# The left sides of the first copied rotation: from the doubled table in four copies, or straight from the projections' table in eight

### What is the reference?

```python
x = (emb - bn_mean) * rsqrt(bn_var + BN_EPS) * bn_weight + bn_bias
V0 = x.reshape(B, 40, 8)
A = relu(relu(V0.mean(-1) @ se_w1.T) @ se_w2.T)
Vse = V0 * A[:, :, None]
def bilinear(V):
    t = einsum('bfe,de->bfd', V, w_bl)
    return t[:, PAIR_I] * V[:, PAIR_J]
p = concatenate([bilinear(Vse), bilinear(V0)], axis=1)
h = relu(p.reshape(B, -1) @ d_w1.T + d_b1)      # 12480 -> 1024
h = relu(h @ d_w2.T + d_b2)                     # 1024 -> 512
out = sigmoid(h @ d_w3.T + d_b3)
```

### Which lines change?

The left sides of rotation 1 are read straight from `t_tab`. A turned group is there in two pieces, the fields from c on and the first c fields, so each of the four copies becomes two: of 56 and of 8 partitions. The eight are issued ahead of the four that fill `t_twice`, and the whole sequence starts when three tiles of weights are rounded, not four. The counts that VectorE waits for in the slots follow. Nothing else differs.

```diff
-COPIES_AT = 4
+COPIES_AT = 3
...
-    LEFT_DMAS = 4
+    FIRST_COPIED = shifted[0]
+
+    def left_dmas(rotation):
+        return 8 if rotation == FIRST_COPIED else 4
...
-        return 16 * LEFT_DMAS * (at // LEFT_RING + 1)
+        return 16 * sum(left_dmas(r) for r in shifted[at % LEFT_RING:at + 1:LEFT_RING])
...
+            def load_first_left():
+                ph, c = FIRST_COPIED
+                slot, signal = left_slot(ph, c), left_in[left_slot(ph, c)]
+                for h, g, j, n in ((0, 0, 0, 2), (1, 1, 0, 1), (1, 2, 1, 2), (0, 3, 2, 1)):
+                    for r0, src in ((0, group_rows(t_tab, ph, g, c * EMB, HALF - c * EMB)),
+                                    (HALF - c * EMB, group_rows(t_tab, ph, g, 0, c * EMB))):
+                        rows = src.shape[0]
+                        sp.dma_start(left[h * HALF + r0:h * HALF + r0 + rows, slot, j:j + n, :],
+                                     src.unsqueeze(1).to_broadcast([rows, n, NB])).then_inc(signal, 16)
...
             sp.wait_ge(w_hi, COPIES_AT)
+            load_first_left()
             load_twice(0)
             sp.wait_ge(twice_in[0], 64)
-            load_left(0, 1)
```

### What did one profiled run look like?

One profiled execution on the slowest core, in us unless ns is written; L12 is line 12 of the kernel. 1 busy time (PEld: TensorE's weight loads), 2 busy tenths in 40 slices (PEclk: granted clock), 3 DMA queues, 4 the chain that ended last, 5 costly groups with the idle time before them and its releaser, 6 DMA issues.

```text
span 299.9 us, 5226 instructions; the slowest of 8 cores (294.0 to 299.9 us)
## 1 busy us (share of the span) xinstructions
PE 290.8 (97%) x1295; PEld 236.2 (79%) x1295; DVE 209.5 (70%) x359; ACT 152.7 (51%) x236; POOL 51.0 (17%) x101
## 2 busy tenths in 40 slices
PE   7899968999999999999999999999999999999996
PEld 3478846888888888888888888888888888888885
DVE  5778827897667666767677766776699967765342
ACT  3769625365554455445545455445766665443110
POOL 0222202122221122112212122212221122100000
PEclk9999997999999999999999999999999999999999
DMA  5899976779999998899878888979686887600000
GB/s 130 253 270 282 316 209 185 238 226 318 280 240 283 301 281 218 171 373 292 299 233 246 302 245 268 280 241 282 205 257 231 219 237 236 205 7 0 2 1 0
DMA packets 30122, 66.44 MB, mean 222 GB/s; under 512 B 4743, under 2 KB 15886, under 8 KB 30094
## 3 DMA queue, kind: packets, MB, share of 16 engines
q0 software_dynamic: 13680, 49.81, 53.7%
q1 hardware_dynamic: 16270, 16.21, 20.8%
q10 hardware_dynamic: 144, 0.09, 0.2%
HBM read 55.34 MB, written 0.00 MB: 185 GB/s over the span
## 4 chain that ended last, share of the span: by engine, by line
PE 84%; DMA 11%; SPq 2%; DVE 1%; issue 1%; ACT 1%; DVEq 0%; ACTq 0%; POOLq 0%
PE bank L807 26%; PE bank L810 26%; PE bank L804 26%; DMA t_twice<-t_tab 4%; DMA wraw<-w 4%; DMA left<-t_twice 2%; PE bank L838 1%; PE bank L840 1%; PE bank L839 1%; SPq L316 1%; SPq L332 1%; PE bank L829 1%; DVE wlo L595 0%; ACT whi L436 0%; PE bank L799 0%
## 5 line engine op out<-in xcount | busy, mean ns | idle before, releaser
L595 DVE TENSOR_TENSOR wlo<-wraw,whi 128x1024 fp32r<-128x1024 f32 x97 | 118.7, 1224 | 61.0 <-ACT whi L436 60.8
L436 ACT ACTIVATE whi<-wraw 128x1024 fp32r<-128x1024 f32 x97 | 102.7, 1059 | 99.6 <-PE bank L810 95.1
L804 PE MATMUL bank<-whi,phi 128*128 128x512 f32 x380 | 117.8, 391 | 2.7 <-ACT phi L449 2.6
L807 PE MATMUL bank<-wlo,phi 128*128 128x512 f32 x380 | 117.9, 392 | 1.3 <-DVE wlo L595 1.3
L810 PE MATMUL bank<-whi,plo 128*128 128x512 f32 x380 | 117.4, 390 | 0.0
L804 PEld LDWEIGHTS bank<-whi,phi 128*128 128x128 f32 x380 | 71.3, 188 | 18.6 <-issue 4.0
L424 POOL DMA_DIRECT2D wraw<-w x95 | 50.3, 530 | 208.2 <-DVE wlo L595 198.9
L807 PEld LDWEIGHTS bank<-wlo,phi 128*128 128x128 f32 x380 | 71.6, 189 | 17.0 <-issue 2.1
L810 PEld LDWEIGHTS bank<-whi,plo 128*128 128x128 f32 x380 | 71.6, 188 | 15.0
L449 ACT ACTIVATE phi<-praw 128x256 fp32r<-128x256 f32 (+1 forms) x98 | 39.5, 403 | 18.6 <-DVE praw L591 16.1
L609 DVE TENSOR_TENSOR plo<-praw,phi 128x256 fp32r<-128x256 f32 x97 | 40.5, 418 | 0.0
(11 more groups left out here) (87 smaller groups left out, 85.6 us busy)
## 6 DMA issues: line engine op xcount, KB each, us to landing
wraw<-w POOLq DMA_DIRECT2D x95, 512.0 KB, 5.6
left<-t_twice SPq DMA_DIRECT2D x26, 128.0 KB, 4.8
w2raw<-w SPq DMA_DIRECT2D x8, 256.0 KB, 6.8
left<-t_twice SPq DMA_DIRECT2D x26, 64.0 KB, 4.9
wraw<-w SPq DMA_DIRECT2D x2, 512.0 KB, 8.5
t_twice<-t_tab SPq DMA_DIRECT2D x8, 128.0 KB, 8.2
within<-t_tab SPq DMA_DIRECT2D x10, 56.0 KB
within<-v_tab SPq DMA_DIRECT2D x10, 56.0 KB
```

What stands on the lines that cost most here:

```text
L436: nc.scalar.activation(whi[:, n % W_RING, :], wraw[:, n % W_RAW, :], ACT.Copy).then_inc(w_hi, 1)
L595: nc.vector.tensor_tensor(wlo[:, n % W_RING, :], wraw[:, n % W_RAW, :], whi[:, n % W_RING, :].bitcast(f32), ALU.subtract).then_inc(w_lo, 1)
L804: nc.tensor.matmul(h1_bank(bt, h), whole, w[0][h], start=False, stop=False)
L807: nc.tensor.matmul(h1_bank(bt, h), whole, w[1][h], start=False, stop=False)
```

### How fast was the old version?

| what | value |
|---|---|
| time, median of 3 runs | 300.11 us (300.0 to 301.46) |
| the profiled execution's own time | 301.43 us |
| its span (core 6, the slowest; core 0 is the fastest) | 299.9 us (294.0) |
| mean granted TensorE clock of the span, core 6 / core 0 | 0.994 / 1.000 |
| TensorE busy | 290.8 us, 97% |
| VectorE idle before a product (L591), ended by the copy of left sides | 5.2 us |
| granted clock 40 to 45 us / 45 to 50 us, core 6 | 1.00 / 0.66 |
| share of the DMA engines in use, 20 to 35 us, core 6 | 1.02 to 1.04 |

### What did the forecast say?

TensorE bounds the kernel from about 12 us; slowest span 299.9 - 5.2 + 0.2 = 294.9 us, plus 1.5 us of time over span gives 296.4, lowered to 296.0 us for unprofiled runs. Range 294.9 to 298.4 us.

### What happened to the run time?

The edit saved 1.5% of the run time.

The changed kernel took 296.05 us (median of 4 runs), the kernel before 300.06 us beside it: a ratio of 0.9854, 95% interval 0.9816 to 0.9892, so 1.5% faster. The profiled execution took 295.99 us with a span of 294.4 us, against 301.43 and 299.9 us.

What follows compares the result with a forecast made beforehand.

Steps and rivals of the forecast that it cites:

- the sum: Slowest core's span: 299.9 - 5.2 + 0.2 = 294.9 us.
- 0.4 us was taken off: From 296.4 us, profiled, to 296.0: unprofiled runs lay about 1.3 us lower, partly by a shorter break.
- one late copy stalled TensorE near 44 us: Slowest core, tile 11's product: gaps of 2.60 and 1.02 us plus 1.56 us of slow matmuls, 5.2 us in all.
- Core 0: Its break was short and it already ran 294.0 us at full clock; the other cores should gather there.
- When the left sides land: Rotation 1's copies on SyncE's queue: landed by 33 us, before the 38.2 us at which VectorE is ready.
- about 5.5 us for the eight issues: Issuing the eight straight copies: 0.65 to 0.74 us each, about 5.5 us.
- the first hop: The copy into t_twice, 13.30 us, ahead of the 7.02 us copy out of it; the change takes it off the path.
- The earlier start: Copies start at the third rounding, done at 14.56 us, in place of the fourth at 18.61 us.
- The price for tile 3's weights: Copies run beside these weights; a delay near 0.5 us should fit, 0.2 us taken off the gain.
- The strongest counter-case: Tile 3's or 4's weights held back 3 to 4 us, TensorE loses clock: about 300.5 us; chance of slower 0.05.
- The doubled table's landing: t_twice lands near 36 us and serves only later tiles, whose needs come after 48 us.

### Why was the prediction right, and where single steps were off?

The prediction was 296.0 us, the time 296.05 us. The agreement to 0.05 us is partly luck: the slowest span was 0.5 us shorter than the sum (294.4 against 294.9 us), and 0.4 us was taken off because executions without the profiler had been faster, which they no longer were (295.81 and 296.10 against 295.99 us).

**The main cause: one late copy stalled TensorE near 44 us, and the stall is gone.** On the slowest core of the kernel before, the product of tile 11, the first that uses copied left sides, waited 5.2 us for them; TensorE stood 2.60 and 1.02 us, then ran at a granted clock that reads 0.66 between 45 and 50 us. The prediction priced this at 5.2 us (3.6 us of gaps and 1.56 us of slow matmuls) and put the slowest span at 294.9 us. It came to 294.4 us, with no gap on any core between 14 and 262 us and no mean clock of a core under 0.999. Core 0, which stood 0.3 us before, kept its 294 us, as foretold. Right behind the gaps, on the slowest core before, the rows of two matmuls each started 0.85 us apart:

```profile
47.26 1.05 PE L810 MATMUL bank<-whi,plo 128*128 128x512 f32 x2
48.11 1.05 PE L804 MATMUL bank<-whi,phi 128*128 128x512 f32 x2
48.97 0.84 PE L807 MATMUL bank<-wlo,phi 128*128 128x512 f32 x2
```

That is 0.43 us for a matmul, where 0.455 us for two, or 227.5 ns for one, is the pace at a clock of 1.00: the 1.2 and 2.4 GHz levels. The Trainium skill's "TensorE: Matmul & The Clock Gate" (section "Wait — 56ns, not 53.3ns?") gives 426.7 ns for 512 columns at the low level, which the trace agrees with, and 215.7 ns at the high one, where this kernel's float32 matmuls measure 227.5 ns.

**When the left sides land.** The prediction said by 33 us, 5 us before use. The traces give only bounds: no core waited, and where the straight copies were started at the fourth rounding, at 19.06 us, the latest start in the two traces of that kernel, the product at 38.51 us, 19.4 us later, still found them. The copies out of the doubled table took 22.6 to 24.7 us from first issue to product. So the forecast was right in direction, and its 33 us is not measured. Its term of about 5.5 us for the eight issues was short: they took 6.6 to 7.3 us.

**What makes the straight way fast.** The prediction spoke of taking the first hop off the path. The runs show that the place in the queue is the larger part. With straight copies issued behind the 512 KB of the doubled table, no hop was left, and the kernel took 298.89 us where the old one took 302.15: measured from the first issue, the left sides came only 0.4 us earlier. With the same straight copies ahead of the table, on the same chip and with the same start, it took 296.18 us, and no core waited: on two of its cores the product started 19.5 us after the first issue with its left sides in place, against 23.5 us in the mean with the table ahead. With both hops kept and 288 KB ahead instead of 512 KB, it took 298.12 us against 302.10: they came 1.8 us earlier. Only the straight way placed first, which removes the hop and the bytes ahead, reached 296.2 us. What the hop costs by itself is not separated. The Trainium skill's "DMA: Bandwidth & Descriptors" (section "Queues, rings and completion order") says that each DMA engine starts the descriptors of one ring in ring order and alternates between the rings of different queues. By the first rule a copy behind 512 KB in SyncE's queue comes late though it waits for nothing, and the trace agrees, with a landing 13.6 us after the issue. Why 288 KB took 13.0 us in the mean, where 512 KB took 15.4 us, was not isolated; that the weights' traffic (DMA share 1.01) is what stretches it is an argument, not shown.

**The earlier start was given a share it does not have.** The prediction counted the start at the third rounding among the gains. With the straight way it is worth nothing that can be measured: 296.37 us with it, 296.20 us without, on one chip. With the old way it is worth about 3 us (299.13 against 302.15). It shifts the doubled table's landing, which leaves the next rotation its margin: without it VectorE waited up to 1.8 us there on some cores (three of sixteen), with it on none.

**The price for tile 3's weights** was set at 0.2 us. It was nothing: between 16 and 24 us TensorE stands on no core of the changed kernel. Its gaps of 0.4 and 0.3 us on two cores come at 12.6 to 13.9 us, before the first copy is issued. The strongest counter-case, weights held back 3 to 4 us, did not occur.

**The doubled table's landing** was put near 36 us and came by 35.4 to 39.6 us, depending on the core, without consequence: no product waited for it.

**Why single measures gained so much for so little.** The straight copies behind the doubled table brought the left sides 0.4 us forward in the mean and the time down by 3.3 us. Part of that may be the chip, as the only trace of the kernel before comes from the first comparison, where it took 300.06 us and not 302.15; the two times are from the same chip. The metric is the slowest of eight cores, and the clock makes the stall steep: in the old kernel's trace, cores that waited 3.0 to 4.6 us for the left sides without a clock fall spanned 294.0 to 296.2 us, and cores that waited 3.8 to 5.2 us with one spanned 297.9 to 299.9 us.

### What carries over to other kernels?

When the DMA engines are full, place first in its queue the copy with the nearest deadline and let it read the oldest source that has the data, even at twice the number of copies; preparing a shared table for later uses goes behind it. Judge a late copy by its slack on the slowest core, since a wait shorter than the buffers between stages costs nothing and one slightly longer costs its excess and, on four of the eight cores here, a stretch at the low clock as well. And when a change moves two knobs, try each alone: here the straight way placed first gives everything, and the earlier start, worth 3 us without it, adds only spare margin.

### What did the runs show of the hardware?

- Between 20 and 35 us, with the DMA engines' share at 0.99 and 1.03, the time of a copy from on-chip memory to on-chip memory grew far less than its size: four copies of 288 KB in all took 13.1 us on core 3 from first issue to landing, four of 512 KB 15.5 us on core 6 of the kernel before (18.68 to 34.16 us).
- A TensorE break of 1.8 us in two pieces (0.77 and 1.02 us, with the straight copies behind the table, core 2) was followed by the low clock, 0.72 in the mean of 44 to 50 us and 0.994 over the span of 298.0 us. In the kernel before, core 4 had breaks of 0.7 and 1.0 us and kept 0.999 and 296.2 us.
- The clock can fall at the start too. In the kernel with 288 KB ahead, core 7 stood 1.74 us before 10.82 us, waiting for rounded weights; the granted clock was 0.50 from 12 to 14 us and the span 296.4 us, about 2 us over the cores that had no gap (293.8 to 294.3 us). With a break of 1.52 us at the same place, core 4 of the kernel with straight copies and the later start kept 1.00 and spanned 295.0 us.
- The kernel before took 300.06 us in the first comparison and 302.15 and 302.10 us on two chips later; the changed kernel took 296.05 us beside the first and 296.37 us beside the last. That the 2 us lie in the stall, which the change removes, is inferred from these times, as the old kernel has no trace from the later chips.
